# GpSimd's low-part splits in the prologue wait for counts of VectorE's masks

### What does this kernel compute?

```python
xz = x @ W_in                                   # [1024, 256] @ [256, 1024]
xp, z = split(xz); xc = silu(conv3(xp) + conv_b)
x_dbl = xc @ W_x                                # dt_in, B, C
dt = softplus(dt_in @ W_dt + b_dt)
h = exp(dt * A) * h + dt * B * xc; y = h . C    # scan over the tokens
...
w = lut[idx]                                    # gate, up, down: 16 values
h = silu(x @ w_gate.T) * (x @ w_up.T); x + h @ w_down.T
```

### What does the change do?

Before five of GpSimd's splits (or groups of them) a wait is put in: GpSimd goes on only when VectorE has finished the given number of mask sets. The order of all engines is left as it was, and no operation is added or taken away.

```diff
+            def beside_psum_work(masks):
+                e.wait_ge(masks_made, KK * masks)
+
+            beside_psum_work(2)
             e.wait_ge(win_hi, 2)
             pool_lo(e, win[1][:, :, DI:2 * DI], win_raw[:, :, DI:2 * DI], win[0][:, :, DI:2 * DI], win_z_lo)
             mamba_low(1)
+            beside_psum_work(4)
             mamba_low(0)
             mamba_low(2)
             xc_low(0)
+            beside_psum_work(5)
             xc_low(1)
+            beside_psum_work(6)
             xc_low(2)
+            beside_psum_work(8)
             xc_low(3)
             e.wait_ge(weight_made, NBUILD)
```

### Where does the old version spend its time?

The page is one execution under the profiler, slowest core; times in us unless marked ns, Lnnn a source line. Parts: engine busy times, 40 slices in busy tenths (PEclk is TensorE's granted clock), DMA queues, the critical chain, the costliest instruction groups (busy, mean ns, idle before and its releaser), DMA issues.

```text
span 892.6 us, 16339 instructions
## 1 busy us (share of the span) xinstructions
PE 819.5 (92%) x6056; PEld 708.8 (79%) x6056; DVE 656.9 (74%) x1115; ACT 522.6 (59%) x993; POOL 463.8 (52%) x516
## 2 busy tenths in 40 slices
PE   5779779889789899997999999999999999997898
PEld 3557568668777678886989999999999989997677
DVE  6998999999997756557666667666667666675654
ACT  6567999999993221135655556555565655654222
POOL 4330689989993702516555465554555555532100
PEclk9999999999999999999999999999999999999999
DMA  7435541211110300581011110011111011201100
GB/s 246 160 123 160 183 155 48 66 49 48 48 36 1 118 24 25 185 322 30 19 37 48 36 49 29 8 49 36 49 36 37 13 36 48 76 1 63 65 24 25
DMA packets 29742, 62.77 MB, mean 70 GB/s; under 512 B 2688, under 2 KB 15776, under 8 KB 29152
## 3 DMA queue, kind: packets, MB, share of 16 engines
q1 hardware_dynamic: 29664, 61.72, 21.0%
HBM read 47.92 MB, written 13.80 MB: 69 GB/s over the span
## 4 chain that ended last, share of the span: by engine, by line
PE 61%; POOL 8%; DVE 6%; ACT 5%; issue 5%; POOLq 0%; ACTq 0%; DVEq 0%
PE psum L313 18%; PE psum L314 17%; PE psum L315 17%; POOL weighted L1977 7%; PE psum L994 6%; ACT decay L1215 2%; DVE neg_max L1749 1%; PE psum L981 1%; ACT probs L1337 1%; DVE oT_lo L1769 1%; ACT oT_hi L1354 1%; ACT scaledT L1234 1%; DVE hid_lo L1715 1%; DVE stats L1420 0%; DVE f_tanh L1667 0%
## 5 line engine op out<-in xcount | busy, mean ns | idle before, releaser
L1882 POOL TENSOR_SCALAR probs<-probs,row_inv 128x128 f32<-128x128 f32 (+7 forms) x128 | 96.4, 753 | 182.6 <-DVE row_inv L1755 182.5
L1977 POOL TENSOR_TENSOR weighted<-states,rows 128x512 f32<-128x512 f32 x128 | 155.2, 1248 | 7.6 <-DVE states L1608 5.7
L1348 ACT ACTIVATE pT_hi<-psum 128x512 fp32r<-128x512 f32 (+1 forms) x192 | 87.3, 490 | 100.7 <-PE psum L994 100.7
L1337 ACT ACTIVATE probs<-psum,neg_max 128x128 f32<-128x128 f32 (+7 forms) x128 | 95.1, 743 | 24.1 <-DVE neg_max L1749 19.9
L1763 DVE TENSOR_TENSOR pT_lo<-psum,pT_hi 128x512 fp32r<-128x512 f32 (+1 forms) x192 | 100.6, 552 | 11.3 <-ACT pT_hi L1348 10.1
L1749 DVE TENSOR_REDUCE neg_max<-psum 128x1 f32<-128x128 f32 (+7 forms) x128 | 95.6, 747 | 7.8 <-PE psum L981 7.3
L732 PE MATMUL psum<-ident,scaledT 128*128 128x128 f32 x496 | 80.4, 286 | 19.9 <-DVE states L1608 13.1
L1215 ACT ACTIVATE decay<-dt,aneg 128x512 f32<-128x512 f32 x124 | 88.5, 713 | 7.1 <-DVE states L1608 6.8
L994 PE MATMUL psum<-ident,probs 128*128 128x128 f32 x576 | 85.3, 275 | 6.6 <-DVE pT_lo L1763 5.8
L313 PE MATMUL psum<-pT_hi,v_hi 128*128 128x256 f32 x320 | 89.7, 280 | 1.6 <-DVE pT_lo L1763 1.6
L315 PE MATMUL psum<-pT_hi,v_lo 128*128 128x256 f32 x320 | 90.1, 282 | 0.0
(11 more groups left out here) (199 smaller groups left out, 2264.6 us busy)
## 6 DMA issues: line engine op xcount, KB each, us to landing
rows<-bc_dram SPq DMA_DIRECT2D x33, 256.0 KB, 3.2
xn<-q_dram SPq DMA_DIRECT2D x16, 512.0 KB, 4.5
idx<-in_indices SPq DMA_DIRECT2D x8, 688.0 KB, 4.4
wq_raw<-in_Wq SPq DMA_DIRECT2D x8, 512.0 KB, 3.9
q_dram<-qstage SPq DMA_DIRECT2D x1, 4096.0 KB, 13.4
q_dram<-qstage SPq DMA_DIRECT2D x1, 3072.0 KB, 12.6
wgu_hi<-wgu_dram SPq DMA_DIRECT2D x2, 1376.0 KB, 6.8
wgu_lo<-wgu_dram SPq DMA_DIRECT2D x2, 1376.0 KB, 8.8
```

The source lines that it names most:

```text
L1337: nc.scalar.activation(dst, src, ACT.Exp, bias=neg_max[:, h, i:i + 1], accum_out=row_sum[:, h, i:i + 1]).then_inc(exp_done, 1)
L1977: nc.gpsimd.tensor_tensor(weighted[c], state(j), rows[s % 3][:], ALU.mult).then_inc(weighed, 1)
```

### How long did it take before?

| | |
|---|---|
| median of 3 runs | 893.28 us |
| the profiled execution's own time | 894.44 us |
| its span | 892.6 us |
| busy: PE (TensorE) | 819.5 us, 92% |
| busy: DVE (VectorE) | 656.9 us, 74% |
| busy: ACT (ScalarE) | 522.6 us, 59% |
| busy: POOL (GpSimd) | 463.8 us, 52% |
| DVE in 40 slices of 22.3 us, tenths, the first eight | 6 9 9 8 9 9 9 9 |
| PE, the first eight | 5 7 7 9 7 7 8 8 |

### What was predicted before the run?

VectorE was taken to bound the prologue up to the seventh and eighth mask sets, partly stalled. Regaining 12.9 us, less 2 us for new waits, gave 893.3 - 11 = 882.3 us, range 880.0 to 886.0.

### Faster or slower?

Faster: a run takes 1.3% less time than it did.

The change makes the kernel 11.8 us faster: 881.62 us (median of 4 runs, 880.9 to 881.66) against 893.41 us (4 runs, 893.13 to 893.89), a ratio of 0.9866, 95% interval 0.9848 to 0.9883. The profiled execution took 880.9 us, its span is 879.1 us. VectorE's busy time falls from 656.9 to 643.3 us with the same 1115 instructions, while GpSimd's hardly moves (463.8 to 462.8 us).

The account below looks back on a forecast made before the run.

Parts of the forecast that it names:

- 12.9 us of such standstill: Prologue: VectorE time regained by moving GpSimd's splits off masks and small copies, summed over all terms, 12.9 us.
- the copies of `lut_sel`: Four tiny VectorE copies taking 2.93 us beside the split of win; about 2.3 us regained, an estimate.
- sets 0 and 1: Eight masks on VectorE taking 6.29 us where 4.06 would do; 2.2 us regained.
- set 3: Four masks on VectorE taking 6.29 us beside wout_lo and inner_lo, 2.03 with GpSimd idle; 4.3 us regained.
- set 5: Masks on VectorE that meet one inner_lo; 2.1 us regained, as much as for sets 6 and 7.
- sets 6 and 7: Eight masks on VectorE taking 6.12 us where 4.06 would do; 2.1 us regained.
- no loss for the convolutions, lows and gates: Splits' new neighbours in the prologue: a tap reading PSUM keeps 1.28 us beside inner_lo, the split 2.37; nothing deducted.
- 2 us for new waits on ScalarE and TensorE: Prologue: 2 us deducted from the gain because casts, builds and hi parts come due earlier.
- GpSimd has nothing beside VectorE behind `x_dbl`: After the product x_dbl: GpSimd was said to have run nothing beside VectorE there; no time deducted.
- the rest shifts as a whole: Everything behind x_dbl moves earlier by the prologue's net gain, 893.3 - 11 = 882.3 us.
- The last `inner_lo`, held until set 7, hardly holds `x_dbl`: Prologue's end: this split ends some 2.4 us behind set 7, about when build 7 ends, so x_dbl hardly waits.
- The strongest way to the other side: Held splits end the chain themselves and taps slow beside GpSimd; 2 us of waits added, 895.3 us; slower given 0.04.

### Why was the prediction right, and where it was not?

The main cause is as it was said: until the seventh and eighth mask sets VectorE bounds the prologue, and part of its time there was standstill, because masks and small copies stand still while GpSimd's splits run. The forecast added 12.9 us of such standstill: 2.3 for the copies of `lut_sel`, 2.2 for sets 0 and 1, 4.3 for set 3, 2.1 for set 5, 2.1 for sets 6 and 7. The rows before and after give 2.93 - 0.73 = 2.20, 6.29 - 3.99 = 2.30, 6.29 - 2.04 = 4.25, 4.12 - 2.03 = 2.09 and 6.12 - 4.06 = 2.06, in sum 12.9 us.

That it is the neighbour that counts, and not that GpSimd is held back, was shown by letting the same five waits go three masks sooner, so that the splits started beside the rest of a mask set: the kernel took 889.35 us, only 4.7 us less than before, and set 7 ended 7.06 us later than with the change. The first wait alone gave 4.2 us, the other four alone 8.3 us.

**The forecast took no loss for the convolutions, lows and gates that the splits were moved beside.** Right for what reads PSUM: a convolution tap beside `inner_lo` took 1.28 us as ever, two gates of `z` 2.34 us, and the splits 2.4 us. Wrong for gate(1), whose two inputs both lie in SBUF: beside `inner_lo` it took 2.37 us, and 1.21 to 1.22 us in every kernel where it met no split. The forecast put all gates in one class. The trace of the kernel before held a sign against that: `wout_lo`, which began at 32.70 us, took 3.92 us for 2.40, and the end of mask set 2 at 33.23 us accounts for no more than 0.5 us of the 1.5; gate(0), with the same two inputs in SBUF, ran next to it from 33.14 us in its usual 1.22 us. There it was the split that stood still. The Trainium skill, "SBUF — State Buffer", section "Who interferes with whom", has the distinction: a VectorE instruction with two SBUF inputs contends with a GpSimd instruction that reads SBUF, one with at most one SBUF input, outside the two-port modes, does not. The trace agrees with both halves, 2.37 and 1.28 us. Together with 0.27 us in set 2, beside the end of `wdt_lo`, this cost 1.4 us. With the splits cut to 8 columns set 7 ended just 1.46 us earlier, so no other standstill is left there.

**The forecast took off 2 us for new waits on ScalarE and TensorE.** The size of the whole was about right, its place was not. Up to set 7 no such wait arose; a wait of 1.07 us on ScalarE's part of build 1 even vanished. So set 7 ended 13.0 us earlier: 12.9 and 1.07 us less 1.4 us is 12.5 us, and 0.4 us is an earlier start of this execution. Behind set 7, 2.4 us were handed back. First, from set 7 to `x_dbl` it took 3.8 us for 2.4: TensorE stood behind its earlier work, since build 5 and the first matmuls of the last `z` product ran at a granted clock of 0.69 and then 0.51 (0.51 is the lower of the two levels, 1.2 GHz of 2.4). Its view by stretches after the change (length, busy time of PE, PEld, DVE, ACT and POOL with counts, granted clock, DMA share, GB/s):

```profile
44.00:47.80 3.80, 1.79 (x8) 1.13 (x6) 3.80 (x7) 2.88 (x3) 0.00 (x0) 1.00 0.92 260
47.80:50.50 2.70, 2.67 (x49) 1.49 (x49) 2.70 (x3) 2.63 (x3) 2.37 (x1) 0.69 0.40 119
50.50:52.30 1.80, 1.80 (x8) 1.46 (x5) 1.80 (x5) 1.06 (x3) 0.00 (x0) 0.51 0.75 255
```

and the answering stretches without the first wait, where the clock held and `x_dbl` followed set 7 by 2.6 us:

```profile
49.40:53.20 3.80, 1.83 (x8) 1.14 (x7) 3.80 (x7) 2.88 (x3) 0.00 (x0) 1.00 0.94 287
53.20:55.40 2.20, 1.93 (x48) 1.19 (x48) 2.20 (x3) 2.12 (x2) 2.14 (x1) 1.00 0.20 71
```

In both, TensorE had been idle for some 2.0 us waiting for a mask before the build, so these stretches do not tell why the clock fell in the one and not in the other. With all five waits let go three masks sooner, where that build ran at 0.55 and took 3.4 us for 1.93, `x_dbl` followed set 7 by 4.0 us. Second, 1.07 us went to the last two products `dtu` before the scan (3.43 us for 2.36), which also have two SBUF inputs and came just behind the start of GpSimd's `first_drive` (85.54 and 85.28 us); in the five other kernels the first of them began 0.1 to 0.3 us ahead of it, and they took 2.36 us.

**The forecast held that GpSimd has nothing beside VectorE behind `x_dbl`, so that the rest shifts as a whole.** The premise was wrong already before the change: there `first_drive` ran from 97.46 us beside the last two `dtu`, and `weighted` behind it beside the scan and its `dtu` products. The conclusion holds only to about 3 us. In the profiled execution the first half of the scan was 2.8 us shorter (80.95 for 83.77 us), of which 1.8 us lie in four `dtu` products beside `weighted` (3.26 for 5.09 us in sum); from the second half of the scan to the end both kernels took 709.3 us. With other variants of the waits, or with the splits cut to 8 columns, the first half took 82.5 to 83.7 us, and everything from the first scan to the end took 791.3 to 793.6 us, for 793.1 before and 790.2 after. So the 2.8 us look like who happened to come first, not like a gift of the change; that was not tested by itself.

That the time came within 0.7 us of the forecast is therefore in part luck. The 12.9 us were right in each term. But at the start of the first scan 10.6 us were left of them, and of what was lost on the way only TensorE's 1.4 us are of the kind for which the forecast took 2 us off; gate(1) with set 2 (1.4 us) and `dtu` (1.07 us) are not, and the vanished wait (1.07 us) and the earlier start (0.4 us) stood against them. The 2.8 us in the scan were not foreseen at all.

**The last `inner_lo`, held until set 7, hardly holds `x_dbl`.** Right: it ended at 56.48 us, and `x_dbl` began at 57.84 us behind build 7. The strongest way to the other side that the forecast named, a held split that becomes the end of the chain and convolutions that stall, did not happen.

### To carry to other kernels

Look for VectorE operations whose time varies with the same shape and line, and lay GpSimd's timeline beside them: four masks at 2.03 and at 6.29 us were the first sign here, and a third of the 12.9 us. An engine with slack, GpSimd here (52% busy), can be made to wait for the bound engine's own progress so that its work falls beside operations that read PSUM; the test that it is the neighbour that counts is to shift the same waits by a little. Sort the neighbours by where their inputs lie: operations with an input in PSUM lost no more than 0.1 us, those with two inputs in SBUF did. A single wide input in SBUF is no safe sign: the bf16 masks and the copies of `lut_sel` have no more, and they stalled.

### What did the runs show of the hardware that was not expected?

A SCALAR_TENSOR_TENSOR with both inputs in SBUF, float32, stood still beside GpSimd's split like a bf16 mask (2.37 us for 1.21). The loser can be either engine, and it can stand through more than one instruction of the other: with the waits let go three masks sooner the masks of sets 6 and 7 kept 3.98 us, and `inner_lo`, let go behind the first mask of set 7, took 3.64 us for 2.38; a split of `xc` cut to 8 columns, 0.2 to 0.5 us for the other tiles, took 2.84 us beside the last masks of these sets. Copies of four columns, too, wait for a whole split: four of them took 2.93 us beside `win_lo` and 0.73 us without it.
